# Expert layer: two-round lag of the down products, a fourth bank for up products, eight places for gated products

## The edit

Up products cycle through four PSUM banks in place of three (bank 1 is added), gated products have eight places in place of four, and the down products of a round are issued two rounds later in place of one. The banks of the side jobs move: logits to bank 5, and bank 6 (TB), which held only the turned sums, now also holds the turned inputs from quad 8 on and the turned gates of quads 3 and 4. Prep of quads 4 to 6 moves ahead of U0; from quad 8 on one prep stands in each quad in place of four in a row. ScalarE copies the results of a side job in the same slot in which TensorE makes them, ahead of the gelus of this slot, in place of one slot later. VectorE does both multiplications of a slot ahead of the gating steps.

```diff
-    U, YB, LB, TB, BB, XB, PB = (3, 4, 2), 0, 1, 6, 4, 7, 5
+    U, YB, LB, TB, BB, XB = (3, 4, 2, 1), 0, 5, 6, 4, 7
 
     def x_bank(q):
-        return XB if q < 8 else PB
+        return XB if q < 8 else TB
 
     def gate_bank(q):
-        return U[q] if q < 2 else PB if q < 6 else XB
+        return U[q] if q < 2 else TB if q in (3, 4) else XB
...
-    at_prep.update({U0 + 16 * (g - 1) + k: 4 * g + k for g in range(1, GROUPS) for k in range(4)})
-    at_logits = {u + 1: q for u, q in at_prep.items() if q >= 4}
+    at_prep.update({PARTS - 4: 4, PARTS - 3: 5, PARTS - 2: 6, U0 + 1: 7})
+    at_prep.update({U0 + 4 * q - 27: q for q in range(8, QUADS)})
+    at_logits = {PARTS - 14: (0, 1), PARTS - 13: (2, 3), U0 + 3: (4, 5), U0 + 5: (6, 7)}
+    at_logits.update({U0 + 4 * q - 25: (q,) for q in range(8, QUADS)})
...
+    at_up = {U0 + n: (n // NP, n % NP) for n in range(COUNT)}
+    at_down = {u + 2: n for u, n in at_up.items()}
+    at_turn = {U0 + 4 * q + 7: q for q in range(QUADS)}
...
+    def kept_at(u):
+        return u if u >= U0 else u + 1
+
+    at_keep_x = {kept_at(u): q for u, q in at_prep.items()}
+    at_keep_gates = {kept_at(u): q for u, q in at_gates.items()}
+    at_keep_y = {U0 + 4 * q + 5: q for q in range(QUADS)}
...
-            if i >= 3:
-                pe.wait_ge(S["gelu"], i - 2)
-            pe.matmul(ps[:, U[i % 3], :], w1h[:, e, :], xa(q), start=True, stop=False)
-            pe.matmul(ps[:, U[i % 3], :], w1l[:, e, :], xa(q), start=False, stop=True).then_inc(S["up"], 1)
+            if i >= 4:
+                pe.wait_ge(S["gelu"], i - 3)
+            pe.matmul(ps[:, U[i % 4], :], w1h[:, e, :], xa(q), start=True, stop=False)
+            pe.matmul(ps[:, U[i % 4], :], w1l[:, e, :], xa(q), start=False, stop=True).then_inc(S["up"], 1)
...
         def turn(q):
+            bank_free(TB)
             pe.wait_ge(S["yc"], q + 1)
-            if q >= 1:
-                pe.wait_ge(S["fin"], q)
-            else:
-                pe.wait_ge(before["oT"], HALVES)
...
+            readers[TB].append((S["fin"], q + 1))
...
-            if u - 1 in at_prep:
-                keep_x(at_prep[u - 1])
-            if u - 1 in at_gates:
-                keep_gates(at_gates[u - 1])
...
+            if u in at_keep_y:
+                keep_y(at_keep_y[u])
+            if u in at_keep_x:
+                keep_x(at_keep_x[u])
+            if u in at_keep_gates:
+                keep_gates(at_keep_gates[u])
...
+            if u in at_up:
+                q, r = at_up[u]
+                for e in (2 * r, 2 * r + 1):
+                    gelu(q, e)
...
-            if i >= 4:
-                ve.wait_ge(S["down"], (i - 4) // 2 + 1)
-            ve.tensor_tensor(hw[:, e % 4, :], gb[q % 2][:, e, :], hg[:, e % 4, :], ALU.mult).then_inc(S["mult"], 1)
+            if i == 4:
+                ve.wait_ge(before["pv"], HALVES)
+            if q >= 1:
+                ve.wait_ge(S["down"], NP * (q - 1) + e // 2 + 1)
+            ve.tensor_tensor(hw(e), gb[q % 2][:, e, :], hg[:, e % 4, :], ALU.mult).then_inc(S["mult"], 1)
```

More of the change, by code:

```diff
@@ L1601, in attention_phase @@
     return dict(tensor=tensor, vector=vector, scalar=scalar, gpsimd=gpsimd, S=S, first=first(0) - 6, xc=xc, xf=xf, pb=pb,
-                xx=xx, wh=wh, tq=tq, qT=qT, kT=kT, ks=ks)
+                xx=xx, wh=wh, tq=tq, qT=qT, kT=kT, ks=ks, pT=pT)
 def ffn_phase(nc, V, out, sem, ctx, att, kept):
@@ L1653, in ffn_phase @@
     hg = att["pb"][:, 0, 0:16, :].rearrange("p (e r) t -> p e (r t)", e=4)
-    hw = att["qT"][:].rearrange("p b (c r) t -> p (b c) (r t)", r=4)
+    hws = (att["qT"][:].rearrange("p b (c r) t -> p (b c) (r t)", r=4),
+           att["pT"][:].rearrange("p (e r) t -> p e (r t)", e=4))
     gb = (V["h3"][:, 0:E * NT].rearrange("p (e t) -> p e t", e=E), att["tq"][:].rearrange("p (e t) -> p e t", e=E))
@@ L1661, in xa, with hw @@
         return xas[q // 4 % 2][:, q % 4, :]
+    def hw(e):
+        return hws[e // 4][:, e % 4, :]
     w1l, xs, gF = kept
@@ L1682, in ffn_phase @@
     at_prep = {PARTS - 18 + q: q for q in range(4)}
-    at_prep.update({U0 + 16 * (g - 1) + k: 4 * g + k for g in range(1, GROUPS) for k in range(4)})
-    at_logits = {u + 1: q for u, q in at_prep.items() if q >= 4}
-    first_logits = {PARTS - 14: (0, 1), PARTS - 13: (2, 3)}
+    at_prep.update({PARTS - 4: 4, PARTS - 3: 5, PARTS - 2: 6, U0 + 1: 7})
+    at_prep.update({U0 + 4 * q - 27: q for q in range(8, QUADS)})
+    at_logits = {PARTS - 14: (0, 1), PARTS - 13: (2, 3), U0 + 3: (4, 5), U0 + 5: (6, 7)}
+    at_logits.update({U0 + 4 * q - 25: (q,) for q in range(8, QUADS)})
     at_gates = {PARTS - 5: 0, PARTS - 4: 1}
     at_gates.update({U0 + 4 * q - 5: q for q in range(2, QUADS)})
-    gating = {PARTS - 12 + n: (0, n) for n in range(7)}
-    gating.update({U0 + 16 * (g - 1) + 4 + n: (g, n) for g in range(1, GROUPS) for n in range(7)})
+    gating = {PARTS - 12 + n: (0, (n,)) for n in range(7)}
+    gating.update({U0 + 16 * (g - 1) + 5 + n: (g, (n,) if n < 5 else (5, 6)) for g in range(1, GROUPS) for n in range(6)})
     at_weight = {FIRST + 7: 0, FIRST + 10: 5}
@@ L1692, in ffn_phase @@
     at_rr = {16 * GROUPS * 3 + 14: 0, U0 + 15: 1}
-    when = {q: u for u, q in at_prep.items()}
     at_normal = {PARTS - 34 + 4 * q + n: (q, (n,)) for q in range(4) for n in range(4)}
     at_normal.update({PARTS - 16 + 4 * q + n: (4 + q, (n,)) for q in range(4) for n in range(4)})
-    at_normal.update({when[q - 4] + 1: (q, range(4)) for q in range(8, QUADS)})
-    LAST = U0 + COUNT + 3
+    at_normal.update({U0 + 4 * q - 30: (q, range(4)) for q in range(8, QUADS)})
+    at_up = {U0 + n: (n // NP, n % NP) for n in range(COUNT)}
[6 more added lines that the diff above has]
+    at_keep_y = {U0 + 4 * q + 5: q for q in range(QUADS)}
+    LAST = U0 + COUNT + 4
     def tensor(pe, x_bank_readers):
-        readers = {XB: x_bank_readers, PB: [(before["pT"], PARTS)], U[0]: [(before["sq"], HALVES)],
+        readers = {XB: x_bank_readers, TB: [(before["oT"], HALVES)], U[0]: [(before["sq"], HALVES)],
                    U[1]: [(before["qT"], HALVES)]}
@@ L1732, in logits @@
             if q == 4:
-                pe.wait_ge(before["ex"], PARTS)
+                pe.wait_ge(before["pT"], PARTS)
             for r in range(4):
@@ L1777, in down @@
                 e = 2 * p + odd
-                last = pe.matmul(ps[DH * odd:DH * odd + DH, YB, :], fw2[:, e, :], hw[:, e % 4, :],
+                last = pe.matmul(ps[DH * odd:DH * odd + DH, YB, :], fw2[:, e, :], hw(e),
                                  start=False, stop=(p == NP - 1), skip_group_check=True)
@@ L1790, in turn @@
             last.then_inc(S["ft"], 1)
+            readers[TB].append((S["fin"], q + 1))
         def slot(u):
-            s = u - U0
-            q, p = s // NP, s % NP
             if u == at_bias:
@@ L1798, in slot @@
                 pe.wait_ge(S["set"], 3)
[L1799 to L1803, removed]
+            if u in at_up:
+                q, r = at_up[u]
+                for e in (2 * r, 2 * r + 1):
+                    up(q, e)
+            if u in at_down:
+                q, r = at_down[u]
+                down(q, r)
             if u in at_prep:
                 prep(at_prep[u])
[L1806 to L1810, removed]
+            for q in at_logits.get(u, ()):
+                logits(q)
             if u in at_gates:
                 gates(at_gates[u])
-            if p == 1 and 1 <= q <= QUADS:
-                turn(q - 1)
+            if u in at_turn:
+                turn(at_turn[u])
         return slot
@@ L1845, in gelu @@
                 ac.wait_ge(S["mult"], i - 3)
-            ac.activation(hg[:, e % 4, :], ps[:, U[i % 3], :], ACT.Gelu, bias=b1p[:, e:e + 1]
+            ac.activation(hg[:, e % 4, :], ps[:, U[i % 4], :], ACT.Gelu, bias=b1p[:, e:e + 1]
                           ).then_inc(S["gelu"], 1)
@@ L1870, in slot @@
         def slot(u):
-            s = u - U0
-            q, p = s // NP, s % NP
             if u in at_rr:
-                if s >= 0:
+                if u >= U0:
                     ac.preload_act_table_set("natural_log_exp_and_others")
                 scale(at_rr[u])
-                if s >= 0:
+                if u >= U0:
                     ac.preload_act_table_set("gelu_and_others")
-            if u - 1 in at_prep:
-                keep_x(at_prep[u - 1])
-            if u - 1 in at_gates:
-                keep_gates(at_gates[u - 1])
-            if s < 0 and u in gating and gating[u][1] == 4:
-                second_share(0)
-            if s == 0:
-                ac.preload_act_table_set("gelu_and_others")
[L1887 to L1894, removed]
+            if u == U0:
+                ac.preload_act_table_set("gelu_and_others")
+            if u in at_keep_y:
[4 more added lines that the diff above has]
+                keep_gates(at_keep_gates[u])
+            if u in gating and 4 in gating[u][1]:
+                second_share(gating[u][0])
+            if u in at_up:
```

(16 more changed lines are left out.)

## What the kernel has to compute

```python
logits = xn @ Wr + br                       # xn: layer norm of h, 8 experts
top_vals, top_idx = top_k(logits, 2); w = softmax(top_vals)
w_full = scatter of w over the 8 experts    # two non-zero gates for each token
y = 0
for e in range(8):
    h1 = gelu(xn @ W1[e] + b1[e])           # 64 -> 128
    y += w_full[..., e, None] * (h1 @ W2[e] + b2[e])   # 128 -> 64
out = h + y
```

## Where the time went without the edit

| what | value |
| --- | --- |
| time of three runs | 1902.57, 1906.0 and 1908.45 us; median 1906.0 us |
| span of the profiled execution | 1904.0 us (its own time is not listed apart from the three runs) |
| TensorE (PE) busy over the span | 1769.8 us, 93% |
| VectorE (DVE) busy | 1526.9 us, 80% |
| ScalarE (ACT) busy | 1346.5 us, 71% |
| GpSimd (POOL) busy | 918.6 us, 48% |
| gelu, 128 of 128x512 | 81.0 us, 687 ns each |
| down products, 256 matmuls | 69.0 us busy |
| up products, 256 matmuls | 28.3 + 28.2 + 25.1 + 25.1 us busy |
| multiplications by gates, 128 | 46.4 + 42.2 us |

### Its profile

One profiled execution on the slowest core, in us unless ns is written; L12 is line 12 of the kernel. 1 busy time (PEld: TensorE's weight loads), 2 busy tenths in 40 slices (PEclk: granted clock), 3 DMA queues, 4 the chain that ended last, 5 costly groups with the idle time before them and its releaser, 6 DMA issues.

```text
span 1904.0 us, 35529 instructions
## 1 busy us (share of the span) xinstructions
PE 1769.8 (93%) x10789; PEld 1273.9 (67%) x10789; DVE 1526.9 (80%) x3377; ACT 1346.5 (71%) x3865; POOL 918.6 (48%) x1544
## 2 busy tenths in 40 slices
PE   3999999999999987999997899999999999989998
PEld 2778888888887765887775666666666666654443
DVE  5788888888888865566756998999999989886665
ACT  1567776776767753443444999999999999986765
POOL 1122232232232210032237999999999999983200
PEclk9999999999999998999996999999999999999999
DMA  3311111111111100000000000000000000004554
GB/s 95 100 40 44 34 38 46 34 36 47 36 34 46 30 1 1 1 1 1 1 1 1 2 2 2 2 2 2 2 2 2 2 2 2 2 13 173 195 214 164
DMA packets 30520, 69.05 MB, mean 36 GB/s; under 512 B 14108, under 2 KB 14748, under 8 KB 28028
## 3 DMA queue, kind: packets, MB, share of 16 engines
q1 hardware_dynamic: 30332, 66.78, 10.8%
HBM read 45.12 MB, written 2.36 MB: 25 GB/s over the span
## 4 chain that ended last, share of the span: by engine, by line
PE 24%; POOL 18%; issue 10%; DVE 7%; ACT 2%; DVEq 0%; POOLq 0%; ACTq 0%
POOL apb L1575 5%; PE ps L65 4%; PE ps L67 3%; PE ps L66 3%; PE ps L1778 3%; POOL atq L1561 3%; POOL aqr L1561 2%; POOL atq L1568 2%; POOL aqr L1568 2%; PE ps L1201 1%; PE ps L1218 1%; PE ps L1764 1%; PE ps L1228 1%; PE ps L1189 1%; DVE apT L1336 1%
## 5 line engine op out<-in xcount | busy, mean ns | idle before, releaser
L1461 ACT ACTIVATE apb<-ps,amx 128x128 f32<-128x128 f32 x1024 | 362.3, 377 | 11.0 <-DVE amx L1321 8.7
L1575 POOL TENSOR_TENSOR apb<-apb,arc 128x512 f32<-128x512 f32 x256 | 265.8, 1043 | 54.9 <-DVE arc L1329 54.6
L1461 ACT ACTIVATION_READ_ACCUMULATOR apb<-ps,amx 128x1 f32 x1024 | 223.5, 218 | 0.0
L1201 PEld LDWEIGHTS ps<-const,apb 128*128 128x128 f32 x1024 | 109.5, 141 | 153.1 <-DVE apT L1336 85.5
L583 POOL TENSOR_TENSOR h0h<-h0h,const 128x1 fp32r<-128x1 f32 x256 | 46.6, 217 | 338.6 <-DVE h0l L479 338.6
L65 PE MATMUL ps<-h0h,w123h 128*128 128x512 f32 x512 | 203.4, 397 | 0.0
L66 PE MATMUL ps<-h0l,w123h 128*128 128x512 f32 x512 | 203.1, 397 | 0.0
L67 PE MATMUL ps<-h0h,w123l 128*128 128x512 f32 x512 | 203.0, 396 | 0.0
L1336 DVE COPY apT<-ps 128x512 f32<-128x512 f32 x256 | 171.5, 670 | 35.4 <-PE ps L1201 34.9
L1201 PE MATMUL ps<-const,apb 128*128 128x128 f32 x1024 | 166.0, 285 | 34.7 <-DVE apT L1336 28.6
L479 DVE SCALAR_TENSOR_TENSOR h0l<-ps,h0h 128x1024 fp32r<-128x1024 f32 x128 | 156.1, 1219 | 46.9 <-ACT h0h L383 46.9
(11 more groups left out here) (325 smaller groups left out, 5035.6 us busy)
## 6 DMA issues: line engine op xcount, KB each, us to landing
h<-gates SPq DMA_DIRECT2D x8, 2048.0 KB, 7.2
atq<-gates SPq DMA_DIRECT2D x8, 2048.0 KB, 7.1
x0k<-x0h SPq DMA_DIRECT2D x128, 72.0 KB
x<-in_x SPq DMA_DIRECT2D x32, 192.0 KB, 2.6
x0k<-x0l SPq DMA_DIRECT2D x64, 72.0 KB
x0k<-x0h SPq DMA_DIRECT2D x64, 48.0 KB
out<-akT SPq DMA_DIRECT2D x16, 128.0 KB, 1.9
x0k<-x0l SPq DMA_DIRECT2D x32, 48.0 KB
```

The lines of the kernel that those rows point to most:

```text
L1201: last = pe.transpose(ps[:, TB, h * T:(h + 1) * T], pb[:, i % 2, 4 * k + h, :], K["ident"])
L1461: last = ac.activation(pb[:, i % 2, head, :], ps[:, SB[n % 3], h * T:(h + 1) * T], ACT.Exp, bias=mx[:, k, h:h + 1], accum_out=sm[:, i % 2, ...
L1575: po.tensor_tensor(p, p, rc[:, i % 2, 4 * k:4 * k + 4].unsqueeze(2).to_broadcast([T, 4, T]), ALU.mult).then_inc(S["pn"], 1)
```

## On the chip

New time over old: 1.005, so close to no change.

The changed kernel takes 1915.5 us (median of four runs, 1914.2 to 1919.8) against 1906.5 us before: slower, with a ratio of 1.005 (95% interval 1.0036 to 1.0064).

A forecast was written before the change was run, and what follows sets the result against it. The prediction took TensorE to set the pace, so that only its waits could be won. The sum was 7 + 1.2 + 1 - 3, about 6 us less: 1900 us, most likely 1893 to 1908.

The forecast's parts named there:

- VectorE and ScalarE have slack, so only TensorE's waits count: In the expert rounds TensorE is busy 39.22 of 40 us, VectorE and ScalarE near 26; only TensorE's waits can be won.
- would absorb the earlier copies: ScalarE copies ahead of the gelus in the rounds; busy 26 of 40 us and with four banks, it should absorb that.
- The waits at the down products, for a copied sum and for a gelu: TensorE's waits in the rounds, 6.4, 0.7 and 0.6 us, 7.7 in all; about 7 us was expected to go.
- Bank 6, shared by the gates and the turned sums: For quads 3 and 4 TensorE waits for both ScalarE copies before turning the sums: 1.5 us, twice, 3 us lost.
- Three preps: Prep of quads 4 to 6 in the attention's tail: about 0.41 us per four transposes, up to 1.2 us gained.
- One more round of down products: At the end, down products fill the wait for the last gelus: about 1 us gained, by estimate.
- The strongest other side: ScalarE's waits delay up products about 0.7 us in 16 quads, some 11 us: near 1911; slower by over 0.3%: 0.13.

## Looking back

### Why the prediction was wrong

The forecast was some 6 us less, 1900 us; the kernel took 1915.5 us, 9 us more. The main cause is a wait that the forecast put at nothing: TensorE stands still 6.2 us before it turns the gates of quads 4, 8 and 12 (each the first of a group of four quads), because VectorE's gating steps end too late, and its clock halves behind two of these waits, which costs another 2.8 us (4.1 in the slowest execution). With the gating steps begun one slot earlier, and the logits of quads 6 and 7 with them, the changed kernel took 1906.6 us. The rounds (first to last up product) then take 174.1 us in place of 182.8: 5.6 us of the 8.7 are waits at the gates, 2.8 are low clock.

Two edits of the change have to meet for the loss. One is the gating schedule: one slot later, its last two steps joined, behind both multiplications. The other is ScalarE's copies, moved ahead of the gelus of the slot in which TensorE makes what they copy. Late gating put alone into the kernel before cost nothing (1907.7 us, ratio 1.0002). Late gating with the copies of inputs and gates put back one slot cost nothing either (1905.6 us): 4.0 of the 6.2 us at the gates stayed, but the clock stayed up and the down products waited less. So most of the wait comes of the late gating; the copies lengthen it, by 0.6 to 1.0 us at each of the three gates, and with the early copies come the low clock and other small waits. The link is that ScalarE stands before a copy of gates with gelus behind it, so that VectorE's products, and the gating steps after them, come later.

Point by point:

- *VectorE and ScalarE have slack, so only TensorE's waits count.* Right as a bound, wrong as a conclusion. Both are busy for some 26 of 40 us, but each works in a fixed order, and a late step cannot use slack that lies behind it. Slack did help where nothing was late: with the gating in time the same early copies cost nothing that the time shows. The forecast said that ScalarE, with four banks behind it, would absorb the earlier copies. The up products hardly felt them (0.2 us of waits for a gelu). The cost came out on another path, gelu to multiplication to gating to gates, which was never followed, and on which the change had also moved the gating a slot later. This is the step that failed: the gates' wait was put at nothing and measured 6.2 us, with 2.8 us of low clock behind it.
- *The waits at the down products, for a copied sum and for a gelu, 7.7 us, nearly all go.* They fell less: 3.4 of 6.4 us stay at the down products, and the copied sum is waited for as long as before (0.8 us, 0.7 before). Two of these waits are new. The eight places of gated products take over a buffer of the attention, so that the second half of quad 0 has to wait until its last value product has read it (0.88 us). And quad 15 starts before its gates have landed: VectorE waits for the DMA, and TensorE for VectorE:

```profile
1905.28 2.50 DVE L1996 TENSOR_TENSOR aqT<-atq,apb 128x512 f32<-128x512 f32 x4 [4.55 <-DMA atq<-gates]
```

```profile
1906.63 1.08 PE L1793 MATMUL ps<-aqT,fw 128*64 128x512 f32 x4 [1.43 <-DVE aqT L1996]
```

- *Bank 6, shared by the gates and the turned sums, makes the turn of the sums wait for both copies of the gates, 1.5 us, twice.* Right: TensorE waits 1.30 us twice, and 1.96 us pass from the gates to the turn where two groups of transposes lie 0.5 us apart elsewhere:

```profile
1749.36 0.65 PE L1762 MATMUL ps<-const,wpool 128*128 128x128 f32 x4
1751.32 0.66 PE L1801 MATMUL ps<-const,mw 128*128 128x128 f32 x4 [1.30 <-ACT wh L1847]
```

- *Three preps (the turning of a quad's normalised input) moved into the attention's tail save up to 1.2 us.* No gain shows. Their place in the rounds is gone, but the tail is no free room (the preps were not moved back apart). From the gates of quad 0 to the first up product it was 10.61 us before (1708.28 to 1718.89); with the same preps, at full clock, it was 12.05 us in the changed kernel with the old gating schedule put back, with a new wait for a ScalarE copy in it:

```profile
1706.09 0.63 PE L1762 MATMUL ps<-const,wpool 128*128 128x128 f32 x4 [1.12 <-DVE wpool L60]
...
1716.72 1.08 PE L1218 MATMUL ps<-apT,avs 128*64 128x512 f32 x4 [1.06 <-ACT h L1470]
...
1718.14 0.47 PE L1779 MATMUL ps<-w123h,w0s 128*128 128x512 f32 x1
```

- *One more round of down products fills the wait at the end, 1 us.* Wrong in sign: from the last up product to the end it is 9.4 us after, 8.6 before.
- *The strongest other side: ScalarE's in-order waits hold gelus up and some 11 us come back, 1911 us.* Half right. The time of 1911 us was nearer than the forecast's, and ScalarE's early copies are needed for the loss, but it falls on three gates and the clock behind them, not on the up products of sixteen quads.

Without the gates' waits the sum is about nought: 2.4 us gained in the rounds (176.5 to 174.1), 1.4 lost in the attention's tail, 0.8 lost at the end. That agrees with 1906.6 against 1907.2 us, as far as single traces go. So the forecast gain of 6 us would not have come even with the gating in time.

What stays open: whether the changed kernel would gain with both put right, the gating earlier and the copies later; the two were not tried together. Which part of the gating schedule counts most, the late start, the joining or the order, was not tried apart either; nor were the logits of quads 6 and 7, though TensorE's waits name the gate weights and late logits cost nothing once the copies were put back. Of the 8.7 us between the changed kernel's rounds and those with earlier gating, 0.3 us are left unexplained.

### What to carry to other kernels

When a change lets the busiest engine run further ahead of the others, list every place where it still has to meet them, also those that do not show in the list of waits before, and compare the slot in which each input is made with the slot in which it is used, before and after. Moving a copy ahead of other work on an engine that works in order makes that work wait for whatever the copy waits for; the engine's slack pays for this only as long as nothing that hangs on the delayed work is needed soon. A wait of a few microseconds on TensorE can cost half as much again through its clock: here 2.8 us behind 6.2 us of waits.

### What was not expected of the hardware

The waits of 2.12 and 2.73 us at the gates of quads 8 and 12 were followed by half clock in both traces of the changed kernel, up matmuls taking 0.63 us in place of 0.40 and starting 0.43 us apart in place of 0.23. A wait of 2.08 us at the same gates was not, with the copies put back, nor one of 1.33 us at those of quad 4. The page "TensorE: Matmul & The Clock Gate" of the Trainium skill, section "What's actually happening", lists two states of this clock, half and full. Inside such a fall the granted clock reads 0.50 and away from it 1.00, which agrees.

In the attention's tail the fall was not the same from run to run: behind a wait of 1.92 us at the attention's transposes (L1201) the next matmuls ran at full clock in the kernel before and at half in both traces of the changed kernel and in the one with the earlier gating, each time at a cost of some 1.6 us; with the lag put back to one round the same wait brought no fall. The same holds for a wait of 1.12 us at the gates of quad 0: behind it the clock halved in five of the eight traces, at a cost of some 1.5 us, and in the kernel before it did not. Single traces therefore differ by up to 3 us ahead of the rounds through the clock alone. Whether the change makes these falls likelier eight traces cannot tell; the loss in the rounds does not hang on them, since with the earlier gating both falls were there and the rounds were short.
